# Last batch of a transformer block: projections on two bank pairs, turned sums on two banks, gates between the scores of the first two steps

## The diff under test

For the last batch only: the projections of its four token tiles alternate between pair x and pair g; the second follows the first directly, ahead of the previous batch's `down` products, which take other banks. The turned sums alternate between the two banks of pair u. Early scores fill both banks of pair y and are reduced in one instruction for each unit, three in all instead of six. The four groups of gate and up, of which the first stood ahead of `down` and the others among the projections, come between the score units of steps 0 and 1; ScalarE's and VectorE's orders follow.

```diff
-EARLY = 2 * (TT - 1)
-LAST_UNITS = ((1,), (2,), (3,), (4, 5))
+EARLY = 3
...
-        DOWN_BANK = (3, 0, 1, 2)
+        DOWN_BANK, DOWN_BANK_END = (3, 0, 1, 2), (6, 7, 3, 2)
...
+        def qkv_pair(j, k):
+            return pair_g if j == B - 1 and k % 2 else pair_x
+        def turn_bank(j, k):
+            return bank[6 + k % 2] if j == B - 1 else bank[2]
+        def down_bank(i, k):
+            return bank[(DOWN_BANK_END if i == B - 2 else DOWN_BANK)[k]]
...
             def next_batch(i):
                 eight_bits(i + 1)
                 copy_v(i + 1, 0)
-                gelu(i + 1, 0)
+                if i + 1 < B - 1:
+                    gelu(i + 1, 0)
...
+            def last_body(j):
+                for k in range(TT):
+                    if k + 1 < TT:
+                        copy_v(j, k + 1)
+                    hi(j, k)
+                for k in range(TT):
+                    if k == 2:
+                        turned_max(0)
+                    gelu(j, k)
...
+            def early_max(u):
+                tile, p, nh = PAIRS[u]
+                dve.wait_ge(s_e1, u + 1)
+                heads = m_neg[0][:].rearrange("p (o h) t -> p o h t", o=2)[:, :, p:p + nh, tile]
+                scores = pair_y[:, :, 0:nh * width(tile)].rearrange("p o (h k) -> p o h k", h=nh)
+                dve.tensor_reduce(heads, scores, AX.X, ALU.max, negate=True).then_inc(s_e1r, 1)
...
             def next_batch(i):
                 rotary(i + 1, 0)
+                if i + 1 == B - 1:
+                    rotary(B - 1, 1)
                 for k in range(3):
                     add_down(i, k)
...
+            def last_body(j):
+                lo(j, 0)
+                early_max(0)
+                rotary(j, 2)
+                lo(j, 1)
+                early_max(1)
+                rotary(j, 3)
+                lo(j, 2)
+                early_max(2)
+                reduce_max(0, EARLY)
+                lo(j, 3)
+                for u in range(EARLY + 1, NP):
+                    reduce_max(0, u)
+                split_max(0)
+                for u in range(NP):
+                    reduce_max(1, u)
+                split_max(1)
...
+            def early_s1(u):
...
+                for o in range(2):
+                    part = slice(HALF * o, HALF * o + ROWS)
+                    pe.matmul(pair_y[:, o, 0:w], q_st[0][part, p, tile * P:(tile + 1) * P], k_st[0][part, p, 0:w],
+                              start=True, stop=False, skip_group_check=True)
...
             def gate_up(j, k):
...
+                if j == B - 1 and k == 0:
+                    pe.wait_ge(s_rot, TT * B)
+                    pe.wait_ge(s_ve, TT * B)
                 for w, (pair, s) in enumerate(((pair_g, s_ga), (pair_u, s_up))):
+                    if j == B - 1 and k == 0 and w == 1:
+                        pe.wait_ge(s_lo, TT * B + 1)
...
             def next_batch(i):
+                end = i == B - 2
                 qkv(i + 1, 0)
-                gate_up(i + 1, 0)
+                if end:
+                    qkv(i + 1, 1)
+                    pe.wait_ge(s_upc, TT * i + TT)
+                else:
+                    gate_up(i + 1, 0)
...
-            def body(i, last=False):
-                if last:
-                    pe.wait_ge(s_stk[0], 64)
+            def body(i):
                 for k in range(TT):
                     if k > 0:
                         gate_up(i, k)
-                        if last:
-                            early_s1(2 * k - 1)
...
+            def last_body(j):
+                turn_qk(j, 0)
+                early_s1(0)
+                qkv(j, 2)
+                turn_qk(j, 1)
+                early_s1(1)
+                qkv(j, 3)
+                turn_qk(j, 2)
+                early_s1(2)
+                pe.wait_ge(s_rot, TT * j + 3)
+                pe.wait_ge(s_ve, TT * j + 3)
+                s1(0, EARLY)
+                turn_qk(j, 3)
+                gate_up(j, 0)
+                pe.wait_ge(s_e1r, EARLY)
+                for u in range(EARLY + 1, NP):
+                    s1(0, u)
+                gate_up(j, 1)
+                pe.wait_ge(s_stk[1], 64)
+                s1(1, 0)
+                turn_max(0)
+                s1(1, 1)
+                gate_up(j, 2)
+                s1(1, 2)
+                gate_up(j, 3)
+                for u in range(3, NP):
+                    s1(1, u)
```

More of the change, by code:

```diff
@@ L210, in build @@
         block = ctx.enter_context(nc.Block())
[L212 to L216, removed]
+        pair_order = [("s1", 0, u) for u in range(EARLY, NP)] + [("s1", 1, 0), ("max", 0, 0)]
+        pair_order += [("s1", 1, u) for u in range(1, NP)]
         for n in range(-1, STEPS):
@@ L533, in copy_v @@
                 act.copy(v_all[:, bass.ds(C * j, C), k, :],
-                         bank[1][:, 0:D].rearrange("p (c f) -> p c f", c=C)).then_inc(s_ve, 1)
+                         qkv_pair(j, k)[:, 1, 0:D].rearrange("p (c f) -> p c f", c=C)).then_inc(s_ve, 1)
             def gelu(j, k):
@@ L570, in hi @@
                 act.copy(hl[i % 2][:, 0, :, k * P:(k + 1) * P],
-                         bank[2].rearrange("p (c t) -> p c t", c=4)).then_inc(s_hi, 1)
+                         turn_bank(i, k).rearrange("p (c t) -> p c t", c=4)).then_inc(s_hi, 1)
             def next_batch(i):
@@ L600, in body @@
                         gelu(i, k)
-                    if k == 2 and not last:
+                    if k == 2:
                         layernorm(i + 1)
@@ L604, in body @@
                         copy_v(i, k + 1)
-                    elif not last:
+                    else:
                         turned_xn(i + 1)
                     hi(i, k)
[L608 to L614, removed]
+                next_batch(i)
             def turned_max(n):
@@ L623, in turned_max @@
                     act.copy(m_t[:], small_bank("max", n)[0:2 * HG * TT, 0:P]).then_inc(s_mte, 1)
+            def last_body(j):
[4 more added lines that the diff above has]
+                for k in range(TT):
+                    if k == 2:
+                        turned_max(0)
+                    gelu(j, k)
+            first_body()
+            for i in range(1, B - 1):
+                body(i)
+            last_body(B - 1)
             def attn_hi(i, c, tokens=slice(0, T)):
@@ L630, in attn_hi @@
                 act.copy(attn_t[i % 2][0][:, c, tokens], attn[:, tokens]).then_inc(s_ate, 1)
-            turned_max(0)
             act.wait_ge(s_scr[B - 2], 192)
@@ L707, in rotary @@
                 shape = [P, 2, 2 * H, HD]
-                src = bank[0].rearrange("p (h d) -> p h d", h=2 * H).unsqueeze(1).broadcast_to(shape)
+                src = qkv_pair(j, k)[:, 0, :].rearrange("p (h d) -> p h d", h=2 * H).unsqueeze(1).broadcast_to(shape)
                 table = rope_sb[:, k, :].rearrange("p (a d) -> p a d", a=2).unsqueeze(2).broadcast_to(shape)
@@ L715, in add_down @@
                 t = bass.ds(TT * i + k, 1)
-                dve.tensor_tensor(res[:, t, :], bank[DOWN_BANK[k]][:, 0:D].unsqueeze(1), res[:, t, :],
+                dve.tensor_tensor(res[:, t, :], down_bank(i, k)[:, 0:D].unsqueeze(1), res[:, t, :],
                                   ALU.add).then_inc(s_res, 1)
[L719 to L725, removed]
+            def early_max(u):
[4 more added lines that the diff above has]
+                dve.tensor_reduce(heads, scores, AX.X, ALU.max, negate=True).then_inc(s_e1r, 1)
             def reduce_max(n, u):
@@ L790, in lo @@
                 dve.tensor_tensor(hl[i % 2][:, 1, :, k * P:(k + 1) * P],
-                                  bank[2].rearrange("p (c t) -> p c t", c=4),
+                                  turn_bank(i, k).rearrange("p (c t) -> p c t", c=4),
                                   hl[i % 2][:, 0, :, k * P:(k + 1) * P].bitcast(F32),
@@ L849, in first_body, with body @@
                 next_batch(0)
-            def body(i, last=False):
+            def body(i):
                 for k in range(TT):
-                    if last and k > 0:
-                        early_max(2 * k - 1)
                     if k + 1 < TT:
                         rotary(i, k + 1)
-                        if last:
-                            early_max(2 * k)
-                    if last:
-                        lo(i, k)
-                    elif k == 0:
+                    if k == 0:
                         layer_stats(i + 1)
@@ L884, in _ @@
                 body(i)
-            body(B - 1, last=True)
+            last_body(B - 1)
             def turn_pv(n, tokens=slice(0, T)):
@@ L980, in qkv @@
             def qkv(j, k):
+                end = j == B - 1 and k > 0
                 if k == 0:
                     pe.wait_ge(s_xl, C * j + C)
-                if k or j > 0:
+                if (k or j > 0) and not end:
                     pe.wait_ge(s_rot, TT * j + k)
                     pe.wait_ge(s_ve, TT * j + k)
-                if k == 1:
+                if end and k == 1:
```

(48 more changed lines are left out.)

## The program it belongs to

```python
xn = layernorm(x)                                   # (4, 512, 256)
q, k, v = [heads(xn @ W.T) for W in (Wq, Wk, Wv)]   # 16 heads of 16
q, k = rope(q), rope(k)
att = softmax(q @ k.T / sqrt(16) + causal_mask)
attention = merge(att @ v) @ Wo.T
gate = gelu(e4m3(xn) @ e4m3(w_gating[0]))           # products in bf16
up = e4m3(xn) @ e4m3(w_gating[1])
ffn = e4m3(gate * up) @ e4m3(w_linear)
out = x + attention + ffn
```

## Where the time went without the edit

| | us |
|---|---|
| median of 3 runs | 299.39 |
| lowest and highest run | 296.6, 299.51 |
| the profiled execution's own time | 298.79 |
| its span in the trace | 297.1 |
| TensorE busy | 251.4 (85%) |
| VectorE busy | 241.9 (81%) |
| ScalarE busy | 177.2 (60%) |
| GpSimd busy | 118.3 (40%) |

### One profiled run, no edit

The page is one execution under the profiler, slowest core; times in us unless marked ns, Lnnn a source line. Parts: engine busy times, 40 slices in busy tenths (PEclk is TensorE's granted clock), DMA queues, the critical chain, the costliest instruction groups (busy, mean ns, idle before and its releaser), DMA issues.

```text
span 297.1 us, 5640 instructions
## 1 busy us (share of the span) xinstructions
PE 251.4 (85%) x2080; PEld 155.8 (52%) x2080; DVE 241.9 (81%) x348; ACT 177.2 (60%) x333; POOL 118.3 (40%) x196
## 2 busy tenths in 40 slices
PE   0658836699879978995799999999999999998875
PEld 0547512576557746653464555556655555545455
DVE  3798999859998896558776899997989888899573
ACT  2684677536963882452276777785677676784600
POOL 6323660025503522240023556563644635576500
PEclk9966978699999999998557999999999999997899
DMA  6952000045599553530005666655455445200022
GB/s 218 380 188 71 0 3 0 7 132 206 157 183 174 200 202 107 196 149 2 2 10 111 208 217 211 203 124 109 95 136 106 105 71 111 74 2 3 0 74 71
DMA packets 21395, 34.30 MB, mean 115 GB/s; under 512 B 1772, under 2 KB 8556, under 8 KB 21368
## 3 DMA queue, kind: packets, MB, share of 16 engines
q1 hardware_dynamic: 21368, 33.94, 41.2%
HBM read 18.94 MB, written 14.68 MB: 113 GB/s over the span
## 4 chain that ended last, share of the span: by engine, by line
PE 63%; DVE 21%; issue 7%; ACT 4%; DMA 2%; POOL 2%; SPq 0%; DVEq 0%; POOLq 0%; ACTq 0%
PE pair_u L1215 14%; PE pair_g L1184 12%; PE pair_u L1184 6%; PE pair_x L992 4%; PE pair_x L1025 3%; PE pair_x L1223 3%; PE pair_g L1087 3%; DVE rot L710 2%; DVE m_neg L736 2%; DVE prod L759 2%; PE pair_x L993 2%; DVE big L769 2%; DMA w_raw<-L_attn_Wq 2%; PE pair_u L1087 2%; PE pair_y L1223 2%
## 5 line engine op out<-in xcount | busy, mean ns | idle before, releaser
L642 ACT ACTIVATE probs<-pair_g 128x512 f32<-128x512 f32 (+2 forms) x128 | 62.8, 530 | 20.0 <-PE pair_g L1184 18.0
L448 POOL TENSOR_SCALAR_AFFINE_SELECT probs<-probs 128x512 f32<-128x512 f32 x64 | 42.5, 668 | 64.2 <-ACT probs L642 64.2
L736 DVE TENSOR_REDUCE m_neg<-pair_x 128x2 f32<-128x768 f32 (+3 forms) x47 | 48.6, 1035 | 11.3 <-PE pair_x L1012 11.1
L1184 PE MATMUL pair_g<-q_st,k_st 50*128 50x128 f32 (+3 forms) x170 | 54.1, 384 | 2.9 <-ACT probs L642 1.5
L736 DVE TENSOR_REDUCE m_neg<-pair_y 128x2 f32<-128x1024 f32 (+3 forms) x46 | 47.7, 1038 | 3.5 <-PE pair_y L1012 3.5
L423 POOL TENSOR_TENSOR qk<-rot 128x256 f32<-128x256 f32 x16 | 16.9, 1053 | 77.8 <-DVE rot L710 71.7
L1215 PE MATMUL pair_u<-probs,v_st 128*32 128x128 f32 (+3 forms) x512 | 46.2, 461 | 0.0
L1025 PE MATMUL pair_y<-k_st,q_st 48*128 48x128 f32 (+3 forms) x124 | 40.2, 404 | 1.5 <-DVE hl L790 0.9
L642 ACT ACTIVATE probs<-pair_u 128x512 f32<-128x512 f32 (+1 forms) x64 | 33.9, 529 | 10.7 <-PE pair_u L1184 9.3
L1184 PEld LDWEIGHTS pair_g<-q_st,k_st 50*128 50x128 f32 x170 | 28.6, 196 | 21.0 <-ACT probs L642 10.0
L1025 PE MATMUL pair_x<-k_st,q_st 48*128 48x256 f32 (+3 forms) x126 | 33.2, 380 | 1.4 <-DVE m_neg L736 1.4
(11 more groups left out here) (139 smaller groups left out, 581.8 us busy)
## 6 DMA issues: line engine op xcount, KB each, us to landing
q_scr<-hl SPq DMA_DIRECT2D x24, 256.0 KB
k_scr<-hl SPq DMA_DIRECT2D x24, 256.0 KB
q_st<-q_scr SPq DMA_DIRECT2D x32, 192.0 KB, 4.6
k_st<-k_scr SPq DMA_DIRECT2D x32, 192.0 KB, 5.0
res<-L_attn_x SPq DMA_DIRECT2D x4, 512.0 KB, 3.6
out<-res SPq DMA_DIRECT2D x3, 512.0 KB, 3.0
w_raw_gu<-L_ffn_w_gating SPq DMA_DIRECT2D x2, 512.0 KB, 5.7
w_raw_gu<-L_ffn_w_gating SPq DMA_DIRECT2D x1, 1024.0 KB, 9.0
```

The lines of the kernel that those rows point to most:

```text
L448: pool.affine_select(diag, diag, [[0, HG], [1, P]], ALU.is_ge, 0.0, base=0, channel_multiplier=-1).then_inc(s_sel, 1)
L642: act.activation(probs[(n + 1) % 2][tile][:, 2 * o + p:2 * o + p + nh, :], small_bank(n + 1, u, o)[:, 0:nh * w].rearrange("p (h q) -> p h ...
L736: dve.tensor_reduce(heads, scores, AX.X, ALU.max, negate=True).then_inc(s_free[b], 1)
L1184: done = pe.matmul(small_bank(n, u, o)[:, hh * w:(hh + 1) * w], k_st[g][part, p + hh, j * P:(j + 1) * P], q_st[g][part, p + hh, j * P:T], ...
```

## Timing with the edit

The edit saved 1.2% of the run time.

The changed kernel is faster: 294.73 us at the median of four runs (293.59 to 297.25) against 299.1 us (296.6 to 299.51); the ratio is 0.9883 with a 95% interval of 0.9837 to 0.993. In a later comparison the ratio was 0.9906 (0.9855 to 0.9958). Ratios and their intervals leave out executions that fell into a slower state, and so need not be the quotients of the medians.

The account below looks back on a forecast made before the run. It took TensorE as the bound to 135.8 us, VectorE to 146, then TensorE in the loop. An entry 2.8 us sooner and 3.7 from the clock made 299.4 less 6.5, 292.9 us, range 289 to 297.

Parts of the forecast that it names:

- the first term: Entry into the steady loop: TensorE enters near 143 us, 2.8 us won.
- the second: Clock behind 146 us: TensorE stays near 1.00, so 14 us of work take 10.3; 3.7 us won.
- The step on the banks: Last batch's projections and early scores: full-width early reductions and the second pair of projection banks cost TensorE nothing.
- The step on the split: Ahead of step 0's split: three gate and up groups leave, so it starts some 5.6 us sooner, near 133.2.
- The step on the way back: Split to loop entry: three groups (5.6 us) and six score units (about 0.8 each) must fit; entry near 143, not 140.2.
- The step on the clock: Behind 146 us: gates between score units leave TensorE few gaps, clock stays near 1.00; 3.7 us won.
- The strongest way to the other side: Gates wait for ScalarE's two evictions, clock falls near 130, both gains lost: about 302.5 us; slower by over 1% 0.07.

Follow-up runs that it names:

- the repeated trace: The changed kernel run once more with no edit, for a second trace: span 293.8 us, ratio 0.9906 (0.9855 to 0.9958) to the kernel before.

## Review

### Why the prediction was right, and where its reasons were not

The forecast was 292.9 us, 289 to 297, faster by over 1%. Measured were 294.73 us and a ratio of 0.9883 (0.9837 to 0.993), some 3.5 us won; in the later comparison it was 0.9906 (0.9855 to 0.9958), so whether it is over 1% stays open. The direction and the range held, in part by luck. The forecast added 2.8 us for an earlier entry into the loop and 3.7 for the clock. About half of these 6.5 us came: the first term was near in size by another way than forecast, and the second was nothing.

Places are told here as distances in one trace from a mark, the start of `xn_t_l` on VectorE, the low part of the last batch's turned input. The split is VectorE's split of step 0's row maxima; the entry is TensorE's first exponent scores, which open the loop. A half is one early score product on half of TensorE's rows, a pair is two of them on both halves.

**The main cause.** What made the kernel faster is the banks, hardly the place of the gate and up groups. With these groups put back ahead of the split, and the banks of the change kept (the second token tile on its own pair, turned sums on two banks, early scores on both banks of a pair, `down` on free banks), the time was 0.985 of that before (0.9779 to 0.992), an interval that overlaps that of the whole change; the loop was entered 36.33 us behind the mark, against 38.64 before and 35.45 with the whole change. So 2.31 of 3.19 us were there; these 2.31 hold also that the groups, ahead of the split again, stood in a somewhat other order than before. When `down`'s banks and the pairs were undone as well, the entry went to 39.82 us and the time to 1.0061 (1.0014 to 1.0108): nothing was left, though the second projection pair and the two banks for turned sums still stood. The groups moved alone, without the banks, made the kernel slower, 1.0129 (1.0075 to 1.0182), with the entry at 44.12 us.

A wait and an overlap make up this part. Before, two of the previous batch's `down` products went to the banks that the projection still held; TensorE waited 1.05 us for the rotary product:

```profile
112.40 1.04 PE L1073 MATMUL pair_y<-w_dn,act 128*128 128x256 bf16 x8
...
114.49 1.92 PE L1073 MATMUL pair_x<-w_dn,act 128*128 128x256 bf16 x16 [1.05 <-DVE rot L710]
```

After, the four follow each other without a gap (from the timeline of the changed kernel, with the first early pair and the projection behind it):

```profile
111.41 1.92 PE L1111 MATMUL pair_u<-w_dn,act 128*128 128x256 bf16 x16
...
113.17 1.91 PE L1111 MATMUL pair_y<-w_dn,act 128*128 128x256 bf16 x16
...
115.69 0.44 PE L1038 MATMUL pair_y<-k_st,q_st 48*128 48x384 f32 x2 [0.17 <-DVE res L734]
...
116.16 0.49 PE L1023 MATMUL pair_x<-w_qkv_h,xn_t_h 128*128 128x512 f32 x1
```

Undoing `down`'s banks alone, in the kernel with the groups back, cost 0.74 us at the entry in the trace; the times could not tell. The second part is the early scores. A pair of halves on two row halves of TensorE and in two banks took 0.47 us from its start to that of the next work (115.69 to 116.16). One half alone had taken 0.48 before:

```profile
119.33 0.44 PE L1002 MATMUL pair_y<-k_st,q_st 48*128 48x384 f32 x1
...
119.81 0.66 PE L1097 MATMUL pair_y<-ident,qk 128*128 128x128 f32 x4
```

Three pairs instead of six halves so save some 1.4 us of a stretch in which TensorE was 18.00 of 18.80 us busy; with the halves put back, in the order tried, the loss at the entry was 2.75 us. The two losses together are more than the 2.31 us. In that order up groups also waited 1.1 us more (1.6 less 0.5) for VectorE to read turned sums from the ups' banks, which may be why.

**The step on the banks.** "The full-width early reductions and the second pair of projection banks cost TensorE nothing" held for the pairs (0.47 us a pair, 0.48 a half), but it counted them as worth nothing too. This is the step that failed: the trace of the kernel before had both prices, the wait of 1.05 us and six halves of some 0.48 us each, and neither was put into the sum. Together they are some 2.5 us (1.05, and 1.4 for the halves), near the 2.31 measured. The banks also cost a little: an up group waited 0.54 us for VectorE to read turned sums that now stand in its banks. What the second projection pair is worth by itself no run shows.

**The step on the split.** The prediction took 5.6 us of gates out from ahead of the split, since TensorE was bound there, and put the split 5.6 us sooner. It came 6.91 sooner: with the groups put back it was 4.77 us later, and the other 2.14 belong to the banks. The arithmetic held only where the banks left TensorE other work. With the groups moved and the old banks kept, the split came 1.78 us later than before, not sooner: early halves waited 2.2 us for their reductions, `down` 1.3 us for the rotary product and 1.3 for the last part of its own input, and the clock, which had been at 1.00 up to the split, had a mean of 0.90.

**The step on the way back.** The prediction gave the stretch from split to entry 9.8 us (133.2 to 143) instead of 6.94. It took 10.66; without three of the groups it took 7.16. The forecast was near by terms that offset each other. It counted three groups, but one was under way ahead of the split. Its 0.8 us for a score unit of step 1 rests on no row; the six took 0.44 to 0.67 us each at full clock. And it left out TensorE's waits, 3.05 us in all: 2.28 for VectorE's reductions of the maxima and 0.77 for ScalarE's eviction of the up half. From the third group's gate to the fourth's passed 3.14 us, not the 1.89 us of the matmuls: that wait and a score unit of 0.54 us lie between. So what the gates' place wins at the split, 4.77 us, it gives back but for 0.88. The entry was forecast 2.8 us sooner and came 3.19 sooner.

**The step on the clock.** 3.7 us were to come from a clock that stays at full speed. It did not stay, and TensorE had gaps, with the groups between the score units too. In the changed kernel it was busy 8.25 of 11.30 us ahead of the fall, and then ran at half speed, 1.2 GHz, for some 14 us:

```profile
130.00:141.30 11.30, 8.25 (x64) 3.88 (x63) 6.50 (x9) 5.92 (x7) 0.00 (x0) 1.00 0.03 11
141.30:155.20 13.90, 13.03 (x86) 7.14 (x86) 9.19 (x11) 9.44 (x19) 3.28 (x7) 0.51 0.29 58
```

In the kernel before it had been 7.42 of 9.40 us ahead of the fall, and 20 us at half speed:

```profile
130.00:139.40 9.40, 7.42 (x60) 4.26 (x58) 7.03 (x11) 3.47 (x5) 1.98 (x3) 1.00 0.10 39
139.40:159.50 20.10, 17.03 (x113) 9.34 (x113) 14.54 (x16) 9.44 (x19) 3.28 (x7) 0.50 0.20 40
```

The slow stretch is 6 us shorter, but the part that went lay ahead of the loop's entry; behind the entry it lasted as long as before, 13.9 and 13.7 us (139.40 to 159.50, less what lay ahead of 145.76). From the first exponent scores to step 3's turned maxima it took 21.40 us (141.21 to 162.61) and before 21.61 (145.76 to 167.37). This term measured 0.2 us. These are the two stretches, after and before:

```profile
141.21:162.61 21.40, 20.50 (x173) 10.95 (x174) 15.80 (x19) 14.78 (x32) 7.13 (x15) 0.68 0.36 86
```

```profile
145.76:167.37 21.61, 20.67 (x173) 11.08 (x175) 15.79 (x19) 14.79 (x32) 7.14 (x15) 0.67 0.35 80
```

TensorE is busy nearly throughout in both, so a full clock may well be worth something there; how much no run shows.

3.19 and 0.2 make 3.4 us, which agrees with the ratio (1.17% of 299.1 is 3.5 us). In the repeated trace, where no late load came between, the turned maxima of step 15, the last, lay 154.97 us behind the mark, and before 158.36: 3.39 us, kept to the end. In the first trace of the changed kernel a late load of the stacked keys took 2.9 us of it back; that it comes by chance and not by the change is argued from the trace without it, and what delays it was not tried.

**The strongest way to the other side**, gates that wait for evictions and a clock that falls early, was half right. A group waited 0.77 us for an eviction. The clock fell near 141 us and not near 130, and no slow stretch was added: the one that was there before became shorter.

### What to carry to other kernels

When a change moves work and frees buffers at once, price the buffers by their own rows: each wait that a shared bank causes, and each operation that could run beside its twin if it had a bank of its own. Here work moved out of a full stretch was won only as far as the place that received it had room: of 4.77 us won at the split 0.88 were left at the entry. Price such work by its period in the new place, with the waits on other engines, and not by its busy time alone; and ask what fills the place that it leaves: with the old banks kept, TensorE had gaps there, and its clock fell as well. Before a term is put on the clock, ask which engine sets the pace. With the groups ahead of the split, the way from split to entry took 6.94 us at a mean clock of 0.54 in the kernel before, and 6.67 us at 0.78 in the kernel with the groups put back and `down`'s banks undone; VectorE was busy 5.81 us of it in both. The distance between two fixed places tells more than the clock row.

### What the runs showed of the hardware

Two score matmuls of 48 rows on different row halves of TensorE, writing two banks, took 0.44 us together; one alone took the same 0.44 us. The Trainium skill, page "TensorEngine Tiling (Array Packing)", section "Key Properties", says that tiles operate independently and can load weights and multiply in parallel; for the multiplying the trace agrees, with these 0.44 us. The Trainium skill, page "TensorEngine Tiling (Array Packing)", section "Gotcha 1: PSUM Pressure", says that different row tiles cannot access one bank at the same time, which would be why pairs need both banks; no run here puts two halves in one bank at once.

In the first trace of the changed kernel one load of the stacked keys cost a step of the loop 2.9 us. It took 6.21 us from issue to landing, where the profile's page gives a median of 5.0 us, and it was issued 0.06 us behind step 6's turned maxima; in the repeated trace, without the loss, the same load was issued 0.70 us ahead of them. TensorE waited 1.49 us for it, and its clock was at a mean of 0.60 in the 4.30 us behind it.

In the kernel with the groups moved alone, the clock fell to half speed after TensorE had been busy 3.95 of 7.10 us, and 16 matmuls of the `down` products took 3.36 us there; in the kernel before, at full clock, the same 16 took 1.92 us.
